# Output stage in groups of four tiles on three engines, delta stage with fewer transfers and a spread substitution, filters' first loads in order

**Profile.** One profiled execution on the slowest core, in us unless ns is written; L12 is line 12 of the kernel. 1 busy time (PEld: TensorE's weight loads), 2 busy tenths in 40 slices (PEclk: granted clock), 3 DMA queues, 4 the chain that ended last, 5 costly groups with the idle time before them and its releaser, 6 DMA issues. The chain is left out here.

```text
span 5218.0 us, 70004 instructions
## 1 busy us (share of the span) xinstructions
PE 3805.6 (73%) x22220; PEld 2197.8 (42%) x22220; DVE 2695.7 (52%) x3972; ACT 1847.3 (35%) x3142; POOL 1770.7 (34%) x2443
## 2 busy tenths in 40 slices
PE   2676777464278217599999999999999964476998
PEld 2225667243267114244444444444444422343554
DVE  3725521666100044566666666666666646596111
ACT  0311221111011002466666666666666640000111
POOL 0000000210200200466666666666666640000343
PEclk7866775666599658899999999999999986598999
DMA  3124457330444444776666666666676741302343
GB/s 139 33 93 110 109 131 210 111 97 8 143 147 145 153 172 158 231 230 211 209 213 217 216 211 214 213 211 214 212 213 213 221 147 46 109 0 70 101 109 76
DMA packets 550827, 791.61 MB, mean 152 GB/s; under 512 B 101921, under 2 KB 444478, under 8 KB 547147
## 3 DMA queue, kind: packets, MB, share of 16 engines
q1 hardware_dynamic: 504537, 709.51, 42.9%
q10 hardware_dynamic: 30610, 52.86, 4.0%
q0 software_dynamic: 15360, 25.00, 2.3%
HBM read 447.07 MB, written 339.53 MB: 151 GB/s over the span
## 5 line engine op out<-in xcount | busy, mean ns | idle before, releaser
L2105 ACT ACTIVATE att_PT<-att_ps 128x512 f32<-128x512 f32 x2048 | 1177.4, 596 | 682.6 <-PE att_ps L2048 629.9
L2048 PE MATMUL att_ps<-att_Q,att_K 105*128 105x512 bf16 (+7 forms) x2048 | 695.3, 347 | 142.3 <-ACT att_PT L2105 108.0
L2155 DVE TENSOR_REDUCE att_mh<-att_ps 128x1 f32<-128x768 f32 (+6 forms) x832 | 525.5, 657 | 386.0 <-PE att_ps L2027 378.4
L2149 DVE TENSOR_REDUCE att_mh<-att_ps 128x1 f32<-128x1024 f32 x448 | 547.5, 1222 | 262.0 <-PE att_ps L2027 261.4
L2027 PE MATMUL att_ps<-att_K,att_Q 111*128 111x512 bf16 (+7 forms) x2752 | 674.1, 328 | 1.1 <-DMA att_band<-att_sheared 1.1
L2057 PE MATMUL att_ps<-att_PT,att_V 128*32 128x512 f32 x4096 | 555.0, 614 | 0.8 <-ACT att_PT L2105 0.8
L2249 POOL TENSOR_TENSOR att_stage<-att_stage,att_one 128x256 f32<-128x256 f32 x512 | 313.8, 613 | 568.0 <-ACT att_stage L2121 547.1
L2048 PEld LDWEIGHTS att_ps<-att_Q,att_K 105*128 105x128 bf16 (+1 forms) x2048 | 202.3, 99 | 638.5 <-ACT att_PT L2105 534.6
L2220 POOL TENSOR_TENSOR att_near<-att_near,att_nm 128x384 f32<-128x384 f32 (+1 forms) x512 | 398.5, 800 | 0.0
L423 PE MATMUL moe_ps<-moe_xT,moe_win 128*128 128x256 f32 (+1 forms) x1024 | 344.8, 496 | 44.7 <-ACT moe_xT L447 44.7
L2121 ACT COPY att_stage<-att_ps 128x512 f32<-128x512 f32 x512 | 297.8, 582 | 45.2 <-PE att_ps L2002 45.1
(11 more groups left out here) (331 smaller groups left out, 5582.8 us busy)
## 6 DMA issues: line engine op xcount, KB each, us to landing
att_band<-att_sheared SPq DMA_DIRECT2D x512, 384.0 KB, 4.2
att_sheared<-att_stage SPq DMA_DIRECT2D x475, 384.0 KB, 3.0
moe_win<-in_l_w SPq DMA_DIRECT2D x32, 1024.0 KB, 5.3
att_sheared<-att_stage SPq DMA_DIRECT2D x37, 512.0 KB, 3.8
moe_wout<-in_l_w SPq DMA_DIRECT2D x16, 1024.0 KB, 8.6
att_Q<-q ACTq DMA_DIRECT2D x186, 64.0 KB, 3.9
att_K<-k ACTq DMA_DIRECT2D x186, 64.0 KB, 3.7
fir_band<-in_fir_bands ACTq DMA_DIRECT2D x16, 576.0 KB, 8.3
```

The source lines that it names most:

```text
L2048: mm = pe.matmul(bank[:, lo * P:hi * P], K[p][0:rows, j * P:(j + 1) * P], Q[p][0:rows, (4 * q + lo) * P:(4 * q + hi) * P], start=True, sto ...
L2105: act.activation(PT[:, n % PTS, :], ps[:, 4 + n % 2, :], ACT.Exp, scale=SCALE).then_inc(sem["pt"], 1)
L2149: v.reduce_max(mh[:, i, at:at + 1], cols_of(lo, hi), AX.X).then_inc(sem["sc_max"], 1)
L2155: v.reduce_max(mh[:, i, at:at + 1], cols_of(x, y), AX.X)
```

**Timings so far.**

| | us |
|---|---|
| median of three runs | 5238.71 (5227.08 to 5250.44) |
| the profiled execution's own time | 5219.88 |
| span of its profile | 5218.0 |
| VectorE busy in the span | 2695.7 (52%) |
| TensorE busy in the span | 3805.6 (73%) |
| delta stage, first to last state update (QeT) | 459.3 to 732.9 |
| filter stage, first transfer issued to the next stage's first | 742.5 to 908.3 |
| output stage, first transfer issued to the next stage's first | 4271.3 to 4479.2 |

**Reference program.**

```python
# delta rule, chunks of CHUNK positions, per batch and head (64 wide)
A = jnp.where(tril_strict, kb @ jnp.swapaxes(k, -1, -2), 0.0)
inv = solve_triangular(eye + A, jnp.broadcast_to(eye, A.shape), lower=True)
u, w = inv @ v, inv @ kb
def step(S, xs):
    q_i, k_i, u_i, w_i = xs
    attn = jnp.where(tril, q_i @ jnp.swapaxes(k_i, -1, -2), 0.0)
    u_adj = u_i - w_i @ S
    o_i = q_i @ S + attn @ u_adj
    S = S + jnp.swapaxes(k_i, -1, -2) @ u_adj
    return (S, o_i)
...
short, long_, wide = (fir(v, fir_s), fir(v, fir_l), fir(v, fir_wd))   # 3, 31 and 64 taps
...
# second attention: the heads' sums of exp(score)*v are divided by their denominators,
# projected by Wo, and the residuals and the layer norm follow
x = ctx @ Wo + bo + hidden
out = (x - mean(x)) / sqrt(var(x) + eps) * ln_scale + ln_bias + residual
```

**Change tried.** Delta stage: v is stored once per chunk, and its copy by row is made by eight DRAM-to-DRAM transfers for every four chunks; the output's two stores per chunk become one. The key products run ten chunks ahead instead of eight, in twelve buffers. The substitution of later blocks is spread over four chunks, eight steps each. The order of transfers at the start is changed. Filter stage: the second quarter of v and the second and third bands are issued once the first quarter has arrived. Output stage: the denominators are inverted on 128 partitions and moved back to 16, and the rest is done in eight groups of four tiles on VectorE, ScalarE and GpSimd, each group being stored when ready. Of the output stage, whose body is replaced, the lines taken out are not repeated here.

```diff
-    KEPT = 2 * PER
-    V_STORES = 16 * B * (1 + P // 32)
+    KEPT, TKEPT, AHEAD = 3 * PER, 2 * PER, 10
+    STEPS = {-1: (1, 0, 12), 0: (1, 12, 22), 1: (1, 22, 31)}
+    for x, first in ((2, 2), (3, 6)):
+        for n in range(4):
+            STEPS[first + n] = (x, 8 * n, min(8 * n + 8, Q4 - 1))
...
+        keys_bank = lambda c: 4 if c >= AHEAD else (0, 2)[c - TKEPT] if c >= TKEPT else 6 * (c % 2)
...
                 def store_v(c):
                     sp.wait_ge(sem["vtok_ready"], c + 1)
+                    sp.dma_start(both(vtok_out, c), vtok[c % 2][:].rearrange("p (b u) d -> p b (u d)", b=B)).then_inc(v_stored[c % 2], 16)
+                def reorder_v(x):
+                    for s in v_stored:
+                        sp.wait_ge(s, 16 * (x + 1) * PER // 2)
+                    blocks = PER * P // 32
                     for b in range(B):
-                        n = b * C + c
-                        rows = vtok[c % 2][:, b * H0:(b + 1) * H0].rearrange("p u d -> p (u d)")
-                        sp.dma_start(vtok_out[n * P:(n + 1) * P, :], rows).then_inc(v_stored[c % 2], 16)
-                        for m in range(P // 32):
-                            part = vtok[c % 2][32 * m:32 * m + 32, b * H0:(b + 1) * H0]
-                            sp.dma_start(vrow_out[:, :, n * (P // 32) + m, :].rearrange("h r d -> r h d"), part).then_inc(v_stored[c % 2], 16)
-
+                        rows = vtok_out[b * S + x * PER * P:b * S + (x + 1) * PER * P, :].rearrange("(n r) f -> r n f", r=32)
+                        for h in range(H0):
+                            at = b * S // 32 + x * blocks
+                            sp.dma_start(vrow_out[h, :, at:at + blocks, :], rows[:, :, h * DK:(h + 1) * DK]).then_inc(sem["reordered"], 16)
...
+                load_key(0)
                 for b in range(B):
                     sp.dma_start(beta[:, :, b * H0:(b + 1) * H0], beta_d[b * S:(b + 1) * S, :].rearrange("(c p) h -> p c h", p=P)).then_inc(sem["consts"], 16)
-                for c in range(PER):
+                for c in range(1, PER):
                     load_key(c)
                 load_eye(0)
                 for c in range(PER):
                     diagonals_out(c)
                 diagonals_in(0)
-                for c in range(PER, KEPT):
+                for c in range(PER, AHEAD):
                     load_key(c)
                 load_eye(1)
                 load_all(2)
                 inverses(0)
+                for c in range(PER, TKEPT):
+                    diagonals_out(c)
+                diagonals_in(1)
+                for c in range(AHEAD, AHEAD + 2):
+                    load_key(c)
+                for c in range(TKEPT, AHEAD):
+                    diagonals_out(c)
                 store_v(0)
                 store_v(1)
-                for c in range(PER, KEPT):
-                    diagonals_out(c)
-                diagonals_in(1)
-                for c in range(KEPT, KEPT + 2):
-                    load_key(c)
                 for c in range(C):
                     x, at = divmod(c, PER)
-                    if at == 0 and x and x + 1 < C // PER:
-                        diagonals_in(x + 1)
+                    if c in (2, 6):
+                        diagonals_in((c + 6) // PER)
                     if c + 3 < C:
                         sp.wait_ge(sem["vtok_ready"], c + 1)
                         sp.wait_ge(sem["pm_ready"], c + 1)
                         load_all(c + 3)
-                    if c + KEPT < C:
-                        diagonals_out(c + KEPT)
-                    if c + KEPT + 2 < C:
-                        load_key(c + KEPT + 2)
+                    if c + AHEAD < C:
+                        diagonals_out(c + AHEAD)
+                    if c + AHEAD + 2 < C:
+                        load_key(c + AHEAD + 2)
                     if at == 1 and x + 1 < C // PER:
                         inverses(x + 1)
                     if c + 2 < C:
                         store_v(c + 2)
+                    if at == 2 and c > 2:
+                        reorder_v(x - 1)
+                    if c == C - 1:
+                        reorder_v(x)
                     sp.wait_ge(sem["o_ready"], c + 1)
-                    for b in range(B):
-                        n = b * C + c
-                        rows = O[c % 2][:, b * H0:(b + 1) * H0].rearrange("p u d -> p (u d)")
-                        sp.dma_start(delta_out[n * P:(n + 1) * P, :], rows).then_inc(stored[c % 2], 16)
...
                 def key_products(c):
                     pe.wait_ge(k_first[c % 4], 16 * B * (c // 4 + 1))
-                    if c >= KEPT:
-                        pe.wait_ge(sem["pm_ready"], c - KEPT + 1)
+                    if c >= AHEAD:
+                        pe.wait_ge(sem["pm_ready"], c - AHEAD + 1)
+                    elif c == TKEPT + 1:
+                        pe.wait_ge(sem["attn_ready"], 2)
                     elif c >= 2:
                         pe.wait_ge(sem["A_ready"], c - 1)
...
                 substitute(0, 0, Q4 - 1)
-                for c in range(PER, KEPT):
+                for c in range(PER, AHEAD):
                     by_beta(c)
                 v.wait_ge(sem["cleared"], 3)
                 diagonal(0)
                 diagonal(1)
+                substitute(*STEPS[-1])
                 for t in range(C):
-                    x, at = divmod(t, PER)
-                    steps = (0, 8, 16, 24, 31)[2 * at:2 * at + 3] if x + 1 < C // PER and at < 2 else None
-                    if steps:
-                        substitute(x + 1, *steps[0:2])
+                    if t in STEPS:
+                        x, first, past = STEPS[t]
+                        substitute(x, first, (first + past) // 2)
...
                         diagonal(t + 2)
-                    if steps:
-                        substitute(x + 1, *steps[1:3])
+                    if t in STEPS:
+                        substitute(x, (first + past) // 2, past)
...
                 sp.wait_ge(zeroed, 4)
                 load_v(0)
+                sp.wait_ge(v_in[0], 16 * 3 * B)
                 load_v(1)
...
-                for n in range(3):
-                    load_bands(n)
+                load_bands(0)
+                act.wait_ge(v_in[0], 16 * 3 * B)
+                load_bands(1)
+                load_bands(2)
...
+    GT = 4
+    NG, BG = NT // GT, S // BANK
     with Phase(nc, tag) as ph:
+        X, Y, Z = (ph.sb(s, [P, NT, D]) for s in "xyz")
+        sq = [ph.sb(f"sq{i}", [P, GT, D]) for i in range(2)]
         ctxT = ph.sb("ctxT", [P, KT, N])
+        flat = ph.sb("flat", [P, B, S * H1 // P])
         den = ph.sb("den", [H1, N])
         spread = ph.sb("spread", [H1, D])
         w = ph.sb("w", [P, KT, D])
         rows = ph.sb("rows", [P, 3, D])
+        total, less, var, rstd, shift = (ph.sb(s, [P, NT]) for s in ("total", "less", "var", "rstd", "shift"))
+        epsc = ph.sb("epsc", [P, 1])
         ps = ph.ps()
+        names = ("weights_in", "x_in", "z_in", "eps_set", "spread_out", "scaled", "biased", "prod", "summed", "total_ready", "less_ready", "squared",
+                 "var_ready", "std_ready", "rstd_ready", "shift_ready", "normed", "z_ready", "weighted", "out_ready", "stored")
+        sem = {n: ph.sem(n) for n in names}
+        flat_in, inverted, den_in, ctx_in = ([ph.sem(f"{n}{i}") for i in range(B)] for n in ("flat_in", "inverted", "den_in", "ctx_in"))
+        part = lambda t, g: t[:, GT * g:GT * (g + 1)]
         with ph.block() as block:
             @block.sync
             def _(sp):
                 for b in range(B):
+                    for q in range(BG):
+                        sp.dma_start(flat[32 * q:32 * q + 32, b], ctx_d[:, b, q, DH, :].rearrange("h (e c) -> h e c", e=2)).then_inc(flat_in[b], 16)
+                for dst, src in ((spread[:], a["spread"]), (w[:], halves_of(a["Wo"])), (rows[:], a["out_rows"])):
+                    sp.dma_start(dst, src).then_inc(sem["weights_in"], 16)
+                def context(b):
+                    for q in range(BG):
                         for k in range(KT):
+                            at = (b * BG + q) * BANK
                             sp.dma_start(ctxT[:, k, at:at + BANK], ctx_d[8 * k:8 * k + 8, b, q, 0:DH, :]).then_inc(ctx_in[b], 16)
+                context(0)
+                for b in range(B):
+                    sp.wait_ge(inverted[b], 1)
+                    for q in range(BG):
+                        at = (b * BG + q) * BANK
+                        sp.dma_start(den[:, at:at + BANK].rearrange("h (e c) -> h e c", e=2), flat[32 * q:32 * q + 32, b]).then_inc(den_in[b], 16)
+                sp.dma_start(X[:], tiles_of(xn_d)).then_inc(sem["x_in"], 16)
+                context(1)
+                sp.dma_start(Z[:], tiles_of(x_d)).then_inc(sem["z_in"], 16)
+                for g in range(NG):
+                    sp.wait_ge(sem["out_ready"], g + 1)
```

(158 more changed lines are left out.)

47 lines of the change are left out of this document (11 added, 36 removed).

**After the run.** Run time went down by 1.8%.

The changed kernel takes 5145.57 us (median of four runs, 5137.51 to 5159.0), against 5242.86 us before, measured beside it. That is 97 us faster by the medians, where 129 us were forecast. The ratio on record is 0.9824 of the time before, with a 95% interval of 0.9801 to 0.9846; the ratio of the two medians, 0.9814, lies inside it. The change is clear of the noise, and at 1.5 to 2.0% it is small: whoever calls only 2% or more faster has to call it the same, to which the forecast gave 0.02.

What follows compares the result with a forecast made beforehand. Stages run behind barriers, so savings add: VectorE carries the output stage, TensorE bounds the delta stage after the change. Output 83, delta 45 and filters 1 sum to 129 us; 5239 - 129 = 5110 us, range 5070 to 5155.

Steps and rivals of the forecast that it cites:

- the output stage: Last stage, about 208 us, carried by VectorE: spread reciprocals and passes moved to other engines leave about 125 us, minus 83 us.
- the scaling: Output stage: scaling stays on VectorE and ends about 56 us in because of the second context load.
- the groups: Output stage: eight groups on VectorE, four eighth-passes plus additions and small operations, about 6.5 us each, 52 us.
- The tail: End of the output stage: 10 us of pipeline tail and 6 us of last store.
- The delta stage: State updates 18.2 us apart: substitution spread and fed earlier gives 15 to 15.5 us per step, minus 45 us; TensorE then bounds.
- the old stall of 46.6 us: Delta stage: substitution of 23.3 us of VectorE three times begins only after a stall, 46.6 us together.
- The transfers: Delta stage: a sync queue that issues ten stores of v per chunk delays the substitution's input.
- The filters: Filter stage: first product starts at 767.27; the second block's load now comes later and eats the gain, minus 1 us.
- The way to the other side: Delta stage: substitution pieces in series make steps 26 us, 125 us more; with reordering tail about 5250 us; slower given 0.01.

**Why the time came out within the range, and where the terms missed.**

**The main cause of the measured 97 us is the output stage.** It fell from 207.9 to 140.9 us in the traces, and the kernel with the old output stage put back alone took 5210.4 us against 5145.6. The forecast said 83 us there, for reasons that the trace bears out: reciprocals on 128 partitions (12.94 us each became 1.75), five of nine passes of 8.69 us off VectorE, stores under the computation.

**Two terms of that stage were mis-sized, 16 us together.** The forecast had the scaling done 56 us in, eight groups at 6.5 us and 16 us of tail, 125 us. Measured: 65.4 us, eight groups at 7.43, and 16.1. In the three other traces of the same stage the scaling was done after 58.9 to 60.0 us, so the miss of the first term is 3 to 9 us; that of the groups is the same in all. The tail was forecast without a row to show it.
- The scaling waits for the second half of the context, which the forecast took to arrive as early as before. But now eleven small transfers are issued ahead of the first context load and eight more between it and the residual, so the residual's transfer leaves 17.2 us after the stage's first instead of 7.1. The first transfer of the second half behind it then held the queue for 15.6 us, and for 11.9 to 14.1 in the three other traces. This was read from the issue times, and not tried alone.
- The groups were priced as if GpSimd's work were free for VectorE. With GpSimd's passes left out the stage took 124.6 us, 16 us less, of which 15 lie in the groups and their tail: small operations of 0.17 us had been taking up to 2.35 us, ending when a GpSimd pass ended, and VectorE's busy time in the stage was 80.4 us instead of 65.1. A part of the 15 us can be the time of GpSimd's own passes in the chain. The Trainium skill, on its page "SBUF — State Buffer", section "SBUF: two separate sides", says that VectorE and GpSimd share one pair of ports as an exclusive lock, held for a whole instruction, and that VectorE needs it in a two-port mode or with two inputs from SBUF. By that rule the reductions and the additions from PSUM go on and a scaling with one input and one output in SBUF can be held; the trace agrees (1.22 us for a reduction under GpSimd's pass, 2.35 for the scaling).

**The delta stage was the step that failed.** The forecast gave it 45 us, on the ground that a spread substitution, fed earlier, would leave 15 to 15.5 us per chunk. The stage ended 11 us earlier in the profiled run and 16 to 18 in two other traces with the same code. The spread does not meet blocks that arrive earlier: the transfer for the next blocks stands in the sync queue behind the inverses of the block before, these wait for VectorE's last substitution step, and VectorE needs the next blocks right after it. With the substitution packed into two chunks, a pause of two chunks hides that round trip; spread, nothing does, and the steps to the third and seventh update took 35.2 and 27.1 us. (The kernel before was packed too, but fetched the blocks only in the chunk that uses them.) With that one transfer issued a chunk earlier the kernel took 5127.2 us, the steps were 15.8 us on average and the stage ended 38 us before the old one, near the 45 us that were forecast. TensorE was busy 87% of the time from 432 to 624 us in that kernel; that it bounds the steps then, as forecast, was not tried. With the substitution packed again, and the fetch left where it was, the kernel was as fast as the changed one (5141.4 us). The forecast read the old stall of 46.6 us as something the change removes, without following the order of the new queue.

**The transfers**, ten stores of v in each chunk, were named as what delays that input. The trace with the old stores shows them as a part of it: the transfer left 5 us later, and the wait before the substitution was 38.5 us in all instead of 32.5. In the whole their part is not clear of the noise: that kernel took 5153.5 us, 8 us more than the changed one, with overlapping intervals. The order cost more than the number: moving one transfer brought 18 us.

**The filters** gained 1 us, as forecast: the first product came 6 us earlier after the stage's start, and longer waits, 4.4 us of them for bands, gave most of it back, 165.0 us against 165.8. That the second block of v would hold it up is not seen; the waits are put down to bands.

**The way to the other side** that was named was a substitution in series with each step, at 26 us. Steps longer than that came twice in fifteen, through the wait and not through VectorE's work.

**That the time fell within the range of 5070 to 5155 us is in part luck.** The output stage brought 67 us of 83 and the delta stage 11 to 18 of 45, so with the 1 us of the filters the gain would be 79 to 86 us; the one trace of each kernel gives 61, which from 5239 us leads to 5178, outside the range. The medians give 97. What is known of the difference is in the last section; the forecast had nothing of it.

**What to carry to other kernels.**

When work is spread to fill an engine, the pause that it fills was also the time in which the next input travelled. Write out the queue's order for each step and check that no load for step n+1 stands behind a store that waits for step n. A pass given to GpSimd was not free for VectorE here, where operations of 0.17 us became up to 2.35: price the small operations next to such a pass at up to its length.

**What the runs showed that was not expected.**

The attention stage itself is untouched, yet from the second layer norm's first load to the output stage's first transfer it took 2470.5 and 2472.4 us in the two profiles with the old output stage, and 2481.1 to 2486.3 us in the five with the new one. That is 9 to 16 us given away outside the changed stages. It goes with TensorE's clock: by the clock's records in the traces TensorE was at the lower of its two levels for 290 and 301 us of that stretch in the first two, and for 315 to 342 us in the five. Why it was is open, and two traces against five are few.

The two traces of before and after differ by 61 us: the output stage 67, the delta stage 11 and the filters 1 less, the untouched mixture stage 5 and the attention stage 13 more. The medians differ by 97, for the profiled execution of before (5219.88 us) was faster than its median by 23 us, and that of the changed kernel (5159.0) slower by 13. Here too time and clock go together: before took 5221.3 us at a mean granted clock of 0.845 and 5254.2 at 0.840, the changed kernel 5137.5 at 0.852 and 5159.0 at 0.849. Which stages make up these differences, and what sets the clock, stays open.
